# A new order of the heads' work, early scaled down weights and contiguous expert rows in an attention and MoE kernel

## What was changed

The rows of gate and up weights are laid on the partitions as `(p c)` instead of `(c p)`, so that each partition reads one stretch of DRAM of 3,072 bytes instead of four of 768; x and the projection weights are taken with a stride of four features to match. The q and k halves share one DRAM tensor, from which three transfers a head fetch both; sums and denominators of a head go out together in two transfers. At the end of the attention stage the output is loaded head by head, 16 transfers instead of one, and the denominators lie on 16 partitions instead of 128. The down weights are scaled by ACT in place after the second exp tile of a head, and POOL then makes both halves; gate and up stay split by ACT and DVE. The store of an expert is cut in two, gate and up first. PE, ACT and DVE take the pieces of a head in another order. The diff, without the parts that only rename or resize:

```diff
@@ -53,11 +53,14 @@
     qkvw_t = qkv_w.rearrange("(r p) d -> p r d", p=P)
     outw_t = out_w.rearrange("(r p) d -> p r d", p=P)
 
-    qk_dram = nc.dram_tensor("qk_parts", [2, 2 * D, T], F16, kind="Internal").ap()
-
-
-    o_dram = nc.dram_tensor("o_sums", [D, T], F32, kind="Internal").ap()
-    den_dram = nc.dram_tensor("o_dens", [H, T], F32, kind="Internal").ap()
+
+
+    qk_dram = nc.dram_tensor("qk_parts", [D, 4, T], F16, kind="Internal").ap()
+    QK_AT = ((1, 0), (2, 3))
+
+
+
+    o_dram = nc.dram_tensor("o_sums", [H, HD + 1, T], F32, kind="Internal").ap()
     rden_dram = nc.dram_tensor("o_rdens", [H, T], F32, kind="Internal").ap()
 
     x_tab = nc.dram_tensor("x_parts", [T, 2 * D], F16, kind="Internal").ap()
...
@@ -178,6 +179,11 @@
 
         rel, at = carve(SCRATCH - S - S // 2, [P, S])
         k_rows, at = carve(at, [P, S], F16)
+
+
+
+        def by_chunk(row):
+            return row.rearrange("p (q c) -> p c q", c=C)
 
         w_raw = v_flat[:, 0:(RQ + RO) * D].rearrange("p (r d) -> p r d", d=D)
         xfree = o_all[:, :, :].rearrange("p t d -> p (t d)")
...
@@ -464,29 +471,28 @@
 
                 row, b = (g * 2 + PAIR[l][0]) * HD, PAIR[l][1]
                 tok = slice(b * S, (b + 1) * S)
-                for k, j in enumerate((0, 0, 1)):
-                    sp.dma_start(qs[l][HD * k:HD * (k + 1), :],
-                                 qk_dram[j, bass.ds(row, HD), tok]).then_inc(qk_in[l], 16)
-                for k, j in enumerate((0, 1, 0)):
-                    sp.dma_start(ks[l][HD * k:HD * (k + 1), :],
-                                 qk_dram[j, bass.ds(row + D, HD), tok]).then_inc(qk_in[l], 16)
+                for k, (jq, jk) in enumerate(((0, 0), (0, 1), (1, 0))):
+                    a, b_ = QK_AT[0][jq], QK_AT[1][jk]
+                    sp.dma_start(qks[l][HD * k:HD * (k + 1), :, :],
+                                 qk_dram[bass.ds(row, HD), a:b_ + 1:b_ - a, tok]).then_inc(qk_in[l], 16)
 
             def store_head(h, b):
                 tok = slice(b * S, (b + 1) * S)
                 sp.wait_ge(o_out, h * 2 + (b + 2))
-                o_ = o_dram[bass.ds(h * HD, HD), tok].rearrange("d (i two q) -> d i two q", two=2, q=P)
-                den_ = den_dram[bass.ds(h, 1), tok].rearrange("d (i two q) -> d i two q", two=2, q=P)
+                o_ = o_dram[bass.ds(h, 1), :, tok].rearrange("h d (i two q) -> (h d) i two q", two=2, q=P)
                 for odd in range(2):
-                    sums = o_sb[b].rearrange("d (i q) -> d i q", q=P)[VW * odd:VW * odd + HD + 1, :, :]
-                    sp.dma_start(o_[:, :, odd, :], sums[0:HD, :, :]).then_inc(o_st[b], 16)
-                    sp.dma_start(den_[:, :, odd, :], sums[HD:HD + 1, :, :]).then_inc(o_st[b], 16)
-
-            def load_weights(e, i):
-
-                sp.dma_start(wg_raw[i], w_gate[bass.ds(e, 1), :, :].rearrange("e (c p) i -> p (e c) i", p=P))\
+                    sp.dma_start(o_[:, :, odd, :], o_sb[b].rearrange("d (i q) -> d i q", q=P)[VW * odd:VW * odd + HD + 1, :, :])\
+                        .then_inc(o_st[b], 16)
+
+            def load_gate_up(e, i):
+
+                sp.dma_start(wg_raw[i], w_gate[bass.ds(e, 1), :, :].rearrange("e (p c) i -> p (e c) i", p=P))\
                     .then_inc(wraw_ld[i][0], 16)
-                sp.dma_start(wu_raw[i], w_up[bass.ds(e, 1), :, :].rearrange("e (c p) i -> p (e c) i", p=P))\
+                sp.dma_start(wu_raw[i], w_up[bass.ds(e, 1), :, :].rearrange("e (p c) i -> p (e c) i", p=P))\
                     .then_inc(wraw_ld[i][1], 16)
+
+            def load_down(e, i):
+
                 sp.dma_start(wda_raw[i], w_down[bass.ds(e, 1), 0:IA, :].rearrange("e p d -> p (e d)"))\
                     .then_inc(wraw_ld[i][2], 16)
                 for k in range(2):
@@ -494,36 +500,43 @@
                                  w_down[bass.ds(e, 1), IA:I, :].rearrange("e p d -> p (e d)"))\
                         .then_inc(wraw_ld[i][3], 16)
 
-            def halves_made(heads):
-
-                sp.wait_ge(w16_lo, heads)
-                sp.wait_ge(wd16_lo, heads)
-
-            def store_weights(e, i):
-
-                sp.dma_start(w_tab[bass.ds(e, 1), :, :].rearrange("e p f -> p (e f)"), wslot[:, 1 + i, :])\
+            def store_gate_up(e, i):
+
+                sp.dma_start(w_tab[bass.ds(e, 1), :, 0:WD].rearrange("e p f -> p (e f)"), wslot[:, 1 + i, 0:WD])\
                     .then_inc(w_st[i], 16)
+
+            def store_down(e, i):
+
+                sp.dma_start(w_tab[bass.ds(e, 1), :, WD:NW].rearrange("e p f -> p (e f)"), wslot[:, 1 + i, WD:NW])\
+                    .then_inc(wd_st[i], 16)
 
             def load_expert(s, e):
 
                 sp.dma_start(wslot[:, s, 0:WD], w_tab[e, :, 0:WD].rearrange("e p f -> p (e f)")).then_inc(w_ld, 16)
                 sp.dma_start(wslot[:, s, WD:NW], w_tab[e, :, WD:NW].rearrange("e p f -> p (e f)")).then_inc(wd_ld, 16)
 
-            def four_heads(g, next_expert, first, tail):
+            def four_heads(g, this_expert, first, tail):
 
                 for l, (hh, b) in enumerate(PAIR):
-                    n = g * NL + l
+                    n, i = g * NL + l, l % 2
                     if not (first and l == 0):
-                        halves_made(n)
+                        sp.wait_ge(w16_lo, n)
+                        sp.sem_inc(sp_seen, 1)
                         if not (tail and l > 1):
-                            store_weights(next_expert + l - 2, 1 - l % 2)
+                            store_gate_up(this_expert + l - 1, 1 - i)
                         if not (tail and l == NL - 1):
-                            load_weights(next_expert + l - (E if tail else 0), 1 - l % 2)
+                            load_gate_up(this_expert + l + 1 - (E if tail else 0), 1 - i)
                         store_head(g * 2 + (l + 1) // 2 - 1, 1 - b)
+                    sp.wait_ge(wd16_lo, n + 1)
+                    if not (tail and l > 0):
+                        store_down(this_expert + l, i)
+                    if not (tail and l > 1):
+                        load_down(this_expert + l + 2 - (E if tail or last_loop and l == NL - 1 else 0), i)
                     if not tail:
                         sp.wait_ge(st_full, n * QT + QT)
                         load_head(g + 1, l)
 
+            last_loop = False
             load_head(0, 0)
             for l in range(NL):
                 sp.dma_start(ks[l][AUG:KR, :], k_rows[AUG:KR, :]).then_inc(consts_ok, 16)
@@ -531,26 +544,30 @@
                 load_head(0, l)
             sp.wait_ge(v_free, NT + 4)
             for i in range(2):
-                load_weights(WSLOTS + i, i)
-            four_heads(0, WSLOTS + 1, True, False)
+                load_down(WSLOTS + i, i)
+                load_gate_up(WSLOTS + i, i)
+            four_heads(0, WSLOTS, True, False)
             with sp.Fori(0, H // 2 - 3) as g:
-                four_heads(g + 1, g * NL + (NL + WSLOTS + 1), False, False)
-            four_heads(H // 2 - 2, (H // 2 - 2) * NL + WSLOTS + 1, False, False)
+                four_heads(g + 1, g * NL + (NL + WSLOTS), False, False)
+            last_loop = True
+            four_heads(H // 2 - 2, (H // 2 - 2) * NL + WSLOTS, False, False)
             for i in range(4):
                 sp.wait_ge(list_st[i], NT * K // 4 * 16)
             sp.dma_start(slot_tab[:, :, :], slots.rearrange("(p b) j -> p b j", p=P)).then_inc(list_ld, 16)
-            four_heads(H // 2 - 1, (H // 2 - 1) * NL + WSLOTS + 1, False, True)
-            halves_made(HEADS)
+            four_heads(H // 2 - 1, (H // 2 - 1) * NL + WSLOTS, False, True)
+            sp.wait_ge(w16_lo, HEADS)
             store_head(H - 1, 1)
             for b in range(B):
-                sp.wait_ge(o_st[b], 64 * H + 64)
-
-            sp.dma_start(o_T, o_dram.rearrange("(c p) t -> p c t", p=P)).then_inc(ot_ld, 16)
-            sp.dma_start(rden[:, :], den_dram.rearrange("h (a k) -> (h a) k", k=NR)).then_inc(den_ld, 16)
...
@@ -619,12 +636,13 @@
             pe.sem_inc(s_out, 2)
             pe.wait_ge(ident_ok, 1)
 
-            def turn_w(src, rows, pos):
+            def turn_w(src, rows, pos, features=True):
 
                 pe.wait_ge(tp_lo, pos + 1)
                 view = bank[:, 5 + pos % TB, :].rearrange("p (c q) -> p c q", c=C)
                 for c in range(C):
-                    last = pe.transpose(view[:, c, 0:rows], src[0:rows, c * P:(c + 1) * P], ident[0:rows, 0:rows])
+                    cols = by_chunk(src[0:rows, :])[:, c, :] if features else src[0:rows, c * P:(c + 1) * P]
+                    last = pe.transpose(view[:, c, 0:rows], cols, ident[0:rows, 0:rows])
                 last.then_inc(tp_full, 1)
 
             def turn_x(t):
...
@@ -762,17 +780,39 @@
                     n = g * NL + l
                     more, more2 = not (tail and l == NL - 1), not (tail and l >= NL - 2)
                     (g1, l1), (g2, l2) = ((g + (l + d) // NL, (l + d) % NL) for d in (1, 2))
```

(140 more changed lines are left out.)

## The computation

```python
x = hidden_states                         # (2, 1024, 512) float32
xn = layernorm(x)                         # over the last axis
# attention: B=2, S=1024, D=512, H=16 heads of HD=32
q, k, v = split(xn @ qkv_w.T + qkv_b)     # qkv_w is (1536, 512)
scores = q @ k.T / sqrt(32) + slope[h] * (key_pos - query_pos)
attn = softmax(where(key_pos <= query_pos, scores, -1e9))
s = (attn @ v) @ out_w.T + out_b
# mixture of experts: E=32, top 8, inner size I=192
probs = softmax(xn @ router_w.T)
rw, sel = top_k(probs, 8);  rw = rw / sum(rw)
for e in range(32):                       # w_gate, w_up (32, 512, 192), w_down (32, 192, 512)
    acc += (silu(xn @ w_gate[e]) * (xn @ w_up[e])) @ w_down[e] * weight_of(e)
out = x + s * silu(acc)
```

## Baseline

| | before |
|---|---|
| time, median of 3 | 1311.74 us |
| profiled execution, its time and its span | 1313.34 us, 1311.4 us |
| PE busy | 1162.7 us (89%) |
| DVE busy | 830.4 us (63%) |
| POOL busy | 821.1 us (63%) |
| ACT busy | 688.0 us (52%) |
| DMA | 275.87 MB, mean 210 GB/s |

### Profiler output for the unedited kernel

The page is one execution under the profiler, slowest core; times in us unless marked ns, Lnnn a source line. Parts: engine busy times, 40 slices in busy tenths (PEclk is TensorE's granted clock), DMA queues, the critical chain, the costliest instruction groups (busy, mean ns, idle before and its releaser), DMA issues.

```text
span 1311.4 us, 32168 instructions
## 1 busy us (share of the span) xinstructions
PE 1162.7 (89%) x8902; PEld 670.7 (51%) x8903; DVE 830.4 (63%) x2104; ACT 688.0 (52%) x1240; POOL 821.1 (63%) x672
## 2 busy tenths in 40 slices
PE   4889998888888888969999999999999999998555
PEld 3454335555555555535555555555555555555122
DVE  5537848888888888835555555555555555555677
ACT  2554207887788788864444444444444444443121
POOL 5644736888888888665666666666666665765000
PEclk9998999999999999989999999999999999999799
DMA  8348306988998898858899998989989898876675
GB/s 314 138 138 294 105 7 205 266 261 260 256 271 253 254 274 261 263 162 255 200 209 229 224 217 216 222 184 209 226 199 231 200 217 212 157 138 98 167 235 189
DMA packets 160808, 275.87 MB, mean 210 GB/s; under 512 B 22400, under 2 KB 89344, under 8 KB 156544
## 3 DMA queue, kind: packets, MB, share of 16 engines
q1 hardware_dynamic: 120832, 191.36, 46.1%
q0 software_dynamic: 39936, 84.05, 33.3%
HBM read 164.74 MB, written 110.40 MB: 210 GB/s over the span
## 4 chain that ended last, share of the span: by engine, by line
PE 71%; DVE 11%; issue 8%; DMA 4%; SPq 3%; ACT 1%; POOL 1%; DVEq 1%; ACTq 0%; POOLq 0%
PE bank L642 40%; PE bank L755 8%; PE bank L806 6%; PE bank L713 5%; PE bank L838 3%; PE bank L839 3%; DVE scratch L1291 2%; PE bank L737 2%; PE bank L825 2%; PE bank L724 1%; DMA scratch<-y_sum 1%; SPq L582 1%; DVE rows_f L1306 1%; DMA scratch<-x_parts,tok_idx 1%; DVE mn L1291 1%
## 5 line engine op out<-in xcount | busy, mean ns | idle before, releaser
L642 PE MATMUL bank<-xT_all,scratch 128*128 x2400 | 470.7, 338 | 2.9 <-issue 0.8
L1597 POOL DMA_INDIRECT y_sum<-scratch,row_idx x160 | 253.1, 1582 | 166.3 <-DVE scratch L1394 74.6
L642 PEld LDWEIGHTS bank<-xT_all,scratch 128*128 128x128 f16 x2400 | 223.5, 98 | 132.3 <-issue 11.1
L1291 DVE CUSTOM_DVE_ANT_0 scratch<-bank,scratch 128x1024 f32<-128x1024 f32 (+7 forms) x256 | 191.4, 757 | 56.1 <-PE bank L713 49.6
L980 ACT ACTIVATE scratch<-bank,k_bias 128x1024 f32<-128x1024 f32 (+7 forms) x256 | 185.6, 738 | 71.4 <-PE bank L737 70.6
L755 PE MATMUL bank<-scratch 128*64 128x128 f32 (+3 forms) x960 | 200.5, 434 | 11.6 <-ACT scratch L980 10.5
L1372 DVE SCALAR_TENSOR_TENSOR scratch<-scratch,bank 128x192 f32<-128x192 f32 x160 | 56.6, 354 | 242.2 <-ACT scratch L1031 242.2
L1588 POOL DMA_INDIRECT scratch<-x_parts,tok_idx x160 | 160.7, 1005 | 54.1 <-issue 30.9
L1026 ACT ACTIVATE scratch<-bank 128x1024 f16<-128x1024 f16 x160 | 163.8, 1024 | 55.1 <-PE bank L806 46.4
L1551 POOL DMA_INDIRECT slot_list<-o_all x128 | 140.3, 1096 | 35.1 <-issue 35.0
L1566 POOL TENSOR_SCALAR wT<-wT 128x512 f32<-128x512 f32 x64 | 97.5, 1524 | 53.2 <-ACT xT_all L975 52.7
(11 more groups left out here) (165 smaller groups left out, 1710.9 us busy)
## 6 DMA issues: line engine op xcount, KB each, us to landing
w_parts<-xT_all SPq DMA_DIRECT2D x29, 1280.0 KB, 5.7
xT_all<-w_parts SPq DMA_DIRECT2D x29, 768.0 KB, 5.9
xT_all<-w_parts SPq DMA_DIRECT2D x29, 512.0 KB, 7.6
wT<-in_L_ffn_w_gate_dram SPq DMA_DIRECT2D x32, 384.0 KB, 6.4
wT<-in_L_ffn_w_up_dram SPq DMA_DIRECT2D x32, 384.0 KB, 7.1
y_sum<-scratch SPq DMA_DIRECT2D x4, 2176.0 KB, 8.9
qk_parts<-scratch SPq DMA_DIRECT2D x64, 128.0 KB, 1.9
wT<-in_L_ffn_w_down_dram SPq DMA_DIRECT2D x32, 256.0 KB, 7.2
```

The lines of the kernel that those rows point to most:

```text
L642: ins = pe.matmul(o, aT(i), b(j), start=first and k == 0, stop=last and k == 2, **kw)
L1291: dve.tensor_tensor_reduce(tb[:, at_:at_ + keys], s_[:, 0:keys], alibi[hh][:, S - keys:S], -1.0 / SS, 3.0e38, ALU.add, ALU.min, mn[:, i:i ...
L1597: pool.indirect_dma_start(y_sum[b % 2], bass.IndirectOffsetOnAxis(ap=row_idx[:, b:b + 1].bitcast(U32), axis=0), ysb[b % 4], None, compute_ ...
```

## On the chip

About level: a run takes 0.44% less time than it did.

The changed kernel takes 1304.73 us (median of 7 runs, 1302.6 to 1309.35), the kernel before, run beside it, 1310.01 us: a ratio of 0.9956 with a 95% interval from 0.9936 to 0.9976. It is faster by 5.3 us, where 13.7 us had been forecast, and the range of 1278 to 1314 us holds it. The profiled execution took 1304.36 us, its span is 1302.2 us.

What follows compares the result with a forecast made beforehand. The prediction took attention to be bound by a ring of waits between engines, none of them full. It summed 1311.7 - 16 (attention) + 2 (output loads net 1, strided reads 1) to about 1298 us, range 1278 to 1314.

Steps and rivals of the forecast that it cites:

- The attention stage gives 0.5 us a head, 16 us: Attention stage, 32 heads: new order on PE, ACT and DVE expected to give back 0.5 us a head, 16 us in all.
- the bound: Attention stage: PE's unchanged work needs 10.4 us of each 12.09 us head, so at most 1.7 us a head to gain.
- The ring that it named: Inside an attention head: exp waits for transposed scores, PE for row maxima and exp; this fills PE's 1.7 us gap.
- The new order moves pieces to other places, with the same amount of work: Attention heads: score tiles, weight passes and output copy change places in PE, ACT and DVE order; expected 16 us back.
- a slower outcome of 1328 us from exp waits: Attention: PE waits for exp tiles, 10 us in all, plus 7 us of issues without POOL gain; chance of slower 0.17.
- the sum of the prediction: Whole kernel: 1311.7 us less 16 for attention, plus 1 for output loads against early split, plus 1 for strided reads.
- 7 us lost to the output loads, 6 us gained on GpSimd, 1 us net: End of attention stage: 15 more load issues cost SP 7 us, POOL's early down split saves some 6; 1 us lost.
- No transfer stands on the chain inside a head: Attention head: longer gate and up rows and fewer loads relieve the DMA engines, but no transfer is on the chain.
- two steps of the chain: Attention stage: the same L713 step of two heads, at 382.18 and 394.27, giving one head every 12.09 us.
- The price of the strided reads in the projection stage: Projection stage: strided reads were put at 1 us lost.
- GpSimd's multiplication for a cast, taken as even: Down weights: POOL's multiplication becomes a cast and ACT's pass takes the multiplication; counted as no gain or loss.

## Looking back

### Why the prediction was right on the direction and wrong on the size

**The main cause.** The change makes the attention stage end 21.4 us earlier and then pays most of it back in two stalls of TensorE. The larger is the reciprocal of the softmax sums, which now runs on 16 partitions of 2048 elements: 12.93 us instead of 1.74 us, in the middle of VectorE's work for the expert blocks. With the reciprocal alone put back on 128 partitions the changed kernel took 1295.5 us instead of 1304.7, and its expert stretch (first gate matmul to VectorE's last weighing of an expert block) 621.5 us instead of 634.4, near the 622.3 us of before. The smaller is SyncE's issuing of 16 loads (8.06 us) ahead of the signal that the first experts may be used: with those loads put behind the signal the kernel took 1299.7 us, and TensorE's wait for SyncE fell from 10.1 to 2.3 us. In the profiled executions the sum is -21.4 (attention stage) +4.0 (from there to the experts) +12.1 (experts) -3.9 (last stage) = -9.2 us; the medians differ by 5.3 us. The last term may be chance, as the last stage took 99 to 103 us in all other kernels that have the same tensors in DRAM as one of these two; that is not shown.

**The attention stage gives 0.5 us a head, 16 us: the right mechanism, the size too small.** From the first to the last values matmul the stage took 378.9 us before (199.16 to 578.0) and 356.9 us after (199.68 to 556.6), 0.69 us a head. The prediction took the bound rightly from TensorE's idle time, 1.7 us a head, and guessed how much of it comes back. The ring that it named is where the time went: from 260 to 500 us TensorE waited 24.1 us for the row maxima of VectorE before and 11.5 after, and 5.8 us for exp tiles before and 0.9 after.

**"The new order moves pieces to other places, with the same amount of work": true, but taken as a set of independent gains.** The orders of the engines work only together. In the changed kernel, with TensorE's order alone put back, the stage ended 16.7 us later and the time was 1323.0 us. Yet that order alone, put into the kernel before, took 1353.1 us and ended the stage 40 us later, since TensorE then waits up to 1.3 us in each head for VectorE's copy of the last sums (23.0 us from 260 to 500 us) and 20.3 us for exp tiles. With that copy and ScalarE's rows copy moved as well it took 1319.9 us, and with the whole new order of ScalarE too, but the old transfers, 1409.4 us, because ScalarE waited up to 4.7 us for down weights. With all orders and all transfers of the change, and only GpSimd's multiplication as before, the stage ended at 557.8 us against 556.6. So the last piece lies in the transfers; that it is the separate, earlier load and store of the down weights is read from ScalarE's wait and was not tried apart from the other transfers, such as three loads a head in place of six. The prediction named a slower outcome of 1328 us from exp waits; the changed kernel did not take it, but TensorE's order alone did, in part, and came out worse.

**The reciprocal is in no term of the sum: this is the step that failed.** The diff changes `rden` from 128 partitions of 256 elements to 16 of 2048, and the sum of the prediction has no term for it; the whole stage of the experts stood in it as unchanged, and it took 12.1 us more. The reciprocal's rows of the two traces give the price: 1.74 us for 256 elements a partition is 6.8 ns an element, 12.93 us for 2048 is 6.3 ns. In these two rows the time follows the elements per partition, and the same 32,768 values cost 7.4 times as much on an eighth of the partitions. The Trainium skill says the same of the engine (page "VectorE: DVE Perf Modes", section "Why `tensor_reduce` can't reduce along partition axis"): the data streams along the free dimension, each partition a pipeline of its own. By that rule the trace agrees. The instruction stands in VectorE's order ahead of the next block's `hidden` result, which TensorE needs, and so TensorE stood still for 9.4 us. Behind that its twelve gate and up matmuls of a block took 3.20 us and not 2.11, with a granted clock of 0.76 from 610 to 620 us. With the reciprocal back on 128 partitions both were gone.

**7 us lost to the output loads, 6 us gained on GpSimd, 1 us net: the terms were right in kind, the net was 4.0 us.** The 16 loads took 8.06 us of issuing. A gain on GpSimd was there: TensorE's first transposes for the experts come after 1.3 us of idle time, against 6.7 before, 5.4 us less. It does not reach the experts' products whole: with the loads out of the way the stretch between the stages is 5.6 us, against 9.5 before, so 3.9 us, since 2.3 us of the 5.6 are still a wait for SyncE's signal. No run puts GpSimd's early split back alone.

**No transfer stands on the chain inside a head: right.** The prediction leans on two steps of the chain, which do not show what lies between them; from 380 to 404 us the pieces between them are of TensorE and VectorE. With gate and up rows put back to stretches of 768 bytes the kernel took 1304.7 us, the same, with 162,888 packets instead of 138,312. A DMA share of 0.9 was no bound there: from 260 to 500 us of the changed kernel no engine is seen to wait for a transfer. The price of the strided reads in the projection stage was put at 1 us; the first values matmul of the attention stage starts at 199.68 us in the changed kernel and at 199.16 with the strides taken away, so it is 0.5 us.

**GpSimd's multiplication for a cast, taken as even: nearly.** With it put back the attention stage is 1.2 us longer; that kernel's 1311.2 us are 6.5 us over the changed one, of which its profile shows 2.4 us up to VectorE's last weighing and 4.1 us in the last stage, where both do the same, so these 4.1 us stay unexplained. The cast takes 0.61 us where the multiplication took 1.50, but the subtraction went from 1.16 to 1.44 us.

**The range holds the result by luck.** The stage gave 5.4 us more than forecast, the way to the experts cost 3 us more, and the missing term cost 12.1 us; the errors partly cancel.

### What to carry to other kernels

Put a price on every tile whose shape changes, also where the change is only a side effect of a new layout: read the time per element of a partition from the trace and multiply. When a loop of several engines gets a new order, do not take a part tried alone for its share of the whole: here a part that is worth 16.7 us within the change cost 40 us without the rest. Each engine's order sets what the others wait for, and an early use of data needs an early load. Short issues add up when they stand ahead of a signal: send the signal first.

### What the runs showed of the hardware that was not expected

A VectorE instruction of two operands in SBUF can take four times its time beside one of GpSimd. In the kernel before (timelines of the two engines, two heads in a row):

```profile
379.22 1.04 POOL L1558 TENSOR_SCALAR_AFFINE_SELECT scratch<-scratch 128x1024 f32<-128x1024 f32 x1 [0.31 <-ACT scratch L953]
379.41 0.93 DVE L1306 TENSOR_TENSOR rows_f<-rows_f,rows_all 128x64 f32<-128x64 f32 x1
```

```profile
391.69 0.23 DVE L1306 TENSOR_TENSOR rows_f<-rows_f,rows_all 128x64 f32<-128x64 f32 x1
```

The first, on the chain, lasts until GpSimd's instruction is over; one head later, when only a gather of GpSimd is under way (from 391.41 us), the same instruction takes 0.23 us. From 260 to 500 us its mean was 563 ns before and 225 ns in the changed kernel, where GpSimd's arithmetic has moved behind it: some 0.3 us a head, though no run isolates how much of that reached the end. The Trainium skill tells of this lock (page "SBUF — State Buffer", section "🔬 SBUF: two separate sides"): a VectorE instruction with two SBUF inputs and a GpSimd one that reads SBUF take a shared pair of ports in turn, each for its whole length. By that rule the trace agrees.

One more tensor in DRAM, 128 KB, declared ahead of the reciprocals' tensor, made the last stage 136.2 us long instead of 101.5, with the loads of the partial sums landing after 8.7 us instead of 6.0. The code of the stage is the same in both. The two kernels differ only in whether the sums pass through this tensor or through that of the reciprocals, and lie 39 us apart; some 6 us of these fall in the expert stretch. That it is a matter of where the tensors then lie in DRAM is the likely reading; it was not tested further.
